# VectorE's row norms, block scales and parts of the maxima written with two tensor operands

## The edit

Each changed operation computes the same values in another form. A constant or a scalar per row becomes a second tensor operand, read with stride 0 from a new 128x3 tile `fixed` or from `rstd`; a copy becomes the maximum of a tensor with itself. Three small memsets fill `fixed` at the start of VectorE's list. The operations on the elements of the blocks (L956, L958, L959), the last two of them with constants, stay as they are.

```diff
--- before.py
+++ after.py
@@ -329,6 +329,7 @@
         phalf = sb("phalf", [P, E])
         ident = sb("ident", [P, P])
         identb = sb("identb", [P, P], BF16)
+        fixed = sb("fixed", [P, 3])
         mask_qk = sb("mask_qk", [P, P], BF16)
         mask_kq = sb("mask_kq", [P, P], BF16)
         ones = sb("ones", [P, P])
@@ -817,9 +818,9 @@
                     dve.wait_ge(a["mt"], i - 1)
                 m = mx[:, g % 2]
                 hi, mid, lo = (mpart[:, g % 2, :, k, :] for k in range(3))
-                link(nc.vector, nc.vector.tensor_scalar(hi, m, -1.0, None, ALU.mult))
+                link(nc.vector, nc.vector.tensor_tensor(hi, fixed[:, 2:3].unsqueeze(2).broadcast_to(m.shape), m, ALU.subtract))
                 link(nc.vector, nc.vector.scalar_tensor_tensor(mrest[:], m, -1.0, hi, ALU.mult, ALU.subtract))
-                link(nc.vector, nc.vector.tensor_copy(mid, mrest[:]))
+                link(nc.vector, nc.vector.tensor_tensor(mid, mrest[:], mrest[:], ALU.max))
                 nc.vector.tensor_tensor(lo, mrest[:], mid, ALU.subtract).then_inc(a["mpart"], 1)
             elif name in ("LN", "NORM"):
                 norm_vector(dve, 2 * B * layer + b, name, b, (ld_x[b], 16) if layer == 0 else (M["acc"], (b + 1) * NB))
@@ -946,9 +947,10 @@
 
             link(nc.vector, nc.vector.tensor_reduce(sc, v.rearrange("p (k c) -> p k c", c=BLK), AX.X, ALU.max,
                                                     apply_absolute_value=True))
-            link(nc.vector, nc.vector.tensor_scalar(sc, sc, 1.0 / 6.0, 1e-12, ALU.mult, ALU.max))
+            tiny, below_one = (fixed[:, k:k + 1].broadcast_to(sc.shape) for k in range(2))
+            link(nc.vector, nc.vector.scalar_tensor_tensor(sc, sc, 1.0 / 6.0, tiny, ALU.mult, ALU.max))
             link(nc.vector, nc.vector.reciprocal(inv, sc))
-            return nc.vector.tensor_scalar(inv, inv, 1.0 - 2.0 ** -24, None, ALU.mult)
+            return nc.vector.tensor_tensor(inv, inv, below_one, ALU.mult)
 
         def binades(v, n, inv, tmp):
 
@@ -1121,8 +1123,8 @@
                 if n:
                     dve.wait_ge(N["xt"], n)
                 for t in range(NB):
-                    ins = nc.vector.tensor_scalar(xn[:, t, :] if to is None else to[:, t, :], xs[:, t, :], mv[:, t, 0:1], rstd[:, t:t + 1],
-                                                  ALU.subtract, ALU.mult)
+                    ins = nc.vector.scalar_tensor_tensor(xn[:, t, :] if to is None else to[:, t, :], xs[:, t, :], mv[:, t, 0:1],
+                                                         rstd[:, t:t + 1].broadcast_to([P, D]), ALU.subtract, ALU.mult)
                 ins.then_inc(N["norm"], 1)
 
         def norm_gpsimd(pool, n):
@@ -1701,6 +1703,8 @@
         def _(dve):
             nc.vector.memset(stA[:, 0].rearrange("p h t -> p (h t)"), 0.0).then_inc(cleared, 1)
             nc.vector.memset(ones[:], 1.0).then_inc(made_w, 1)
+            for k, value in enumerate((1e-12, 1.0 - 2.0 ** -24, 0.0)):
+                link(nc.vector, nc.vector.memset(fixed[:, k:k + 1], value))
             for stage, *step in order:
                 if stage in ("A0", "A1"):
                     attention_vector(dve, int(stage[1]), *step)
```

## What the kernel has to compute

```python
def _layernorm(x, eps=1e-05):
    return (x - mean(x)) / sqrt(var(x) + eps)          # over the last axis

x = x + attention0(_layernorm(x))     # 16 heads of 8, causal softmax, Wqkv and Wout
x = x + moe(_layernorm(x))            # 8 experts, top 2, routing by hyperbolic distance
x = x + attention1(_layernorm(x))     # 16 query heads, one key and value head, rope
x = x + fp4_ffn(_layernorm(x))        # below

def fp4_quant_dequant(x):             # along the last axis, in blocks of 16
    xb = x.reshape(shape[:-1] + (shape[-1] // 16, 16))
    scale = max(abs(xb)) / 6.0
    scale = maximum(scale, 1e-12)
    xn = xb / scale
    return GRID[searchsorted(MID, abs(xn))] * sign(xn) * scale

gate = fp4_quant_dequant(x) @ fp4_quant_dequant(w_gate).T   # 128 -> 352
y = fp4_quant_dequant(x) @ fp4_quant_dequant(w_up).T        # 128 -> 352
out = fp4_quant_dequant(silu(gate) * y) @ fp4_quant_dequant(w_down).T
```

## The kernel as it stood

| what | value |
|---|---|
| median of 3 runs | 710.34 us (710.21 to 712.48) |
| the profiled execution: its time, its span | 713.71 us, 712.0 us |
| busy in the span: PE, DVE, ACT, POOL | 580.1, 483.9, 337.1, 223.5 us |
| row norms into `xn` (L1124, 48 of 128x128): shortest, median, longest | 331, 342, 6926 ns |
| block scales of 128x44, L949 and L951 (8 each): mean | 768 and 720 ns |
| the same lines at 128x32 (4 each): mean | 182 and 181 ns |
| split of the maxima, 128x16 (32 each), L820, L821, L822, L823: mean | 236, 208, 261, 175 ns |
| 0 to 120 us: busy PE, DVE, POOL | 85.14, 91.05, 27.47 us |
| 660 to 690 us: busy PE, DVE, ACT, POOL | 18.23, 29.04, 6.98, 22.31 us |
| first row maxima (L812) start at | 38.59 us |

### Profiler output for the unedited kernel

One profiled execution on the slowest core, in us unless ns is written; L12 is line 12 of the kernel. 1 busy time (PEld: TensorE's weight loads), 2 busy tenths in 40 slices (PEclk: granted clock), 3 DMA queues, 4 the chain that ended last, 5 costly groups with the idle time before them and its releaser, 6 DMA issues.

```text
span 712.0 us, 12837 instructions
## 1 busy us (share of the span) xinstructions
PE 580.1 (81%) x4470; PEld 388.7 (55%) x4470; DVE 483.9 (68%) x1168; ACT 337.1 (47%) x646; POOL 223.5 (31%) x224
## 2 busy tenths in 40 slices
PE   1488799989888568979989499597999999997574
PEld 0244466656555337868968366354555666554344
DVE  7489877777983615756553665867777778557993
ACT  1111576766567534435535133255566666763221
POOL 5222020032233252261345024452021102244764
PEclk9999999999999889999989799889999999999985
DMA  8516688683512121122223012313003110000001
GB/s 250 133 25 157 140 225 180 139 192 66 112 44 61 32 74 49 54 75 64 77 65 110 21 31 83 74 47 92 25 24 92 30 44 26 21 5 1 15 16 29
DMA packets 51294, 53.43 MB, mean 75 GB/s; under 512 B 6975, under 2 KB 44081, under 8 KB 51201
## 3 DMA queue, kind: packets, MB, share of 16 engines
q1 hardware_dynamic: 49185, 48.42, 26.8%
q0 software_dynamic: 2048, 4.20, 2.1%
HBM read 33.56 MB, written 21.10 MB: 77 GB/s over the span
## 4 chain that ended last, share of the span: by engine, by line
PE 38%; DVE 18%; ACT 3%; issue 3%; POOL 2%; DMA 0%; POOLq 0%; SPq 0%; DVEq 0%; ACTq 0%
PE ps L616 6%; PE ps L1230 5%; PE ps L597 4%; PE ps L573 4%; DVE mx L812 3%; PE ps L1218 2%; PE ps L642 2%; ACT pT L699 2%; PE ps L576 1%; PE ps L600 1%; PE ps L1209 1%; DVE xn L1124 1%; PE ps L1211 1%; PE ps L1212 1%; PE ps L1210 1%
## 5 line engine op out<-in xcount | busy, mean ns | idle before, releaser
L812 DVE TENSOR_REDUCE mx<-ps 128x2 f32<-128x1024 f32 (+2 forms) x192 | 195.9, 1041 | 67.2 <-PE ps L576 66.4
L699 ACT ACTIVATE pT<-ps 128x512 f32<-128x512 f32 x320 | 182.8, 596 | 56.2 <-PE ps L600 52.7
L576 PE MATMUL ps<-mask_qk,identb 128*128 128x128 bf16 (+2 forms) x352 | 88.2, 251 | 0.0
L600 PE MATMUL ps<-mask_kq,identb 128*128 128x128 bf16 (+1 forms) x320 | 81.3, 254 | 0.0
L616 PE MATMUL ps<-pT,vA 128*32 128x512 f32 (+3 forms) x1024 | 78.0, 439 | 1.4 <-ACT pT L699 1.4
L573 PE MATMUL ps<-kA,stA 128*128 128x512 bf16 (+3 forms) x256 | 59.1, 312 | 22.2 <-DVE mx L812 21.1
L597 PE MATMUL ps<-stB,kA 128*128 128x512 bf16 (+3 forms) x256 | 61.5, 306 | 11.5 <-ACT pT L699 10.9
L597 PE MATMUL ps<-stB 128*128 128x512 bf16 (+3 forms) x256 | 61.4, 306 | 5.8 <-ACT pT L699 4.4
L573 PE MATMUL ps<-stA 128*128 128x512 bf16 (+3 forms) x256 | 58.8, 311 | 8.9 <-DVE mx L812 5.7
L616 PEld LDWEIGHTS ps<-pT,vA 128*32 128x32 f32 x1024 | 40.0, 110 | 32.4 <-issue 21.6
L1254 ACT ACTIVATE pT<-ps 128x512 f32<-128x512 f32 x46 | 27.4, 596 | 64.0 <-PE ps L1212 63.9
(11 more groups left out here) (295 smaller groups left out, 1127.4 us busy)
## 6 DMA issues: line engine op xcount, KB each, us to landing
stA<-stack_scratch SPq DMA_DIRECT2D x48, 192.0 KB, 3.4
stB<-stack_scratch SPq DMA_DIRECT2D x48, 192.0 KB, 4.1
stack_scratch<-part SPq DMA_DIRECT2D x12, 384.0 KB, 3.2
stack_scratch<-part SPq DMA_DIRECT2D x12, 256.0 KB, 3.2
pairs_scratch<-b1r SPq DMA_DIRECT2D x46, 64.0 KB
pT<-pairs_scratch SPq DMA_DIRECT2D x46, 64.0 KB, 1.9
outs_scratch<-pT SPq DMA_DIRECT2D x46, 64.0 KB, 1.5
w_lo<-w_scratch SPq DMA_DIRECT2D x8, 256.0 KB, 3.9
```

The source lines that it names most:

```text
L576: last = pe.matmul(diagonal, identb[:], mask_qk[:].unsqueeze(1).broadcast_to([P, per, P]), start=False, stop=True)
L600: last = pe.matmul(blocks, identb[:], mask_kq[:].unsqueeze(1).broadcast_to(blocks.shape), start=False, stop=True)
L699: act.activation(dst_, src, ACT.Exp, scale=SCALE).then_inc(a["ex"], 1)
L812: nc.vector.tensor_reduce(mx[:, g % 2, qb, heads[0]:heads[0] + nh], src, AX.X, ALU.max).then_inc(a["maxd"], 1)
```

## On the chip

The edit saved 1.2% of the run time.

| | before | after |
|---|---|---|
| median | 711.29 us (710.21 to 712.48, 4 runs) | 703.18 us (702.34 to 706.05, 4 runs) |
| ratio, 95% interval | | 0.9876 [0.9844, 0.9907] |
| profiled execution: time, span | 713.71, 712.0 us | 703.47, 701.7 us |
| busy DVE, POOL | 483.9, 223.5 us | 475.0, 222.4 us |

The kernel became 8.1 us faster, by the medians. The forecast was 694 us, between 689 and 701 us, so the direction was right and the gain was about half of the 17.4 us that the sum had.

The account below looks back on a forecast made before the run. The prediction took VectorE's waits beside GpSimd to delay TensorE's start in the opening and VectorE to set the FP4 stage's end. Gains of 9 + 7.4 + 1 = 17.4 us, less about 1 us held back, gave 694 us (689 to 701).

Parts of the forecast that it names:

- the 17.4 us that the sum had: Whole kernel: 9 us opening, 7.4 us FP4 stage and 1 us maxima splits, before about 1 us was held back.
- the opening: Kernel start: two-tensor row norms would not wait beside GpSimd's memsets, 6.4 us plus 2.6 us, about 9 us.
- the step that failed: FP4 stage: VectorE's two-tensor operations keep their length beside GpSimd, so norms and block scales give about 7.4 us.
- a way to a slower end: Contended places: two-tensor forms hold GpSimd or each other up, FP4 gain vanishes, about 714 us; slower 0.02.
- the rule: VectorE beside GpSimd: scalar-only operations stretch until GpSimd's instruction ends, operations with two tensor operands keep their length.
- the splits: Splits of the maxima: about 0.06 and 0.09 us of waiting lost each, 32 times, mostly off the path; counted 1 us.
- half of a wait given back: FP4 rounds: scalar-only bit mask (L958) would wait instead, so 2.2 us per full round was cut to 1.1 us.

## Review

### Why the prediction was right in the opening and wrong in the FP4 stage

**The main cause of the gain.** The kernel got faster because the first eight row norms no longer wait for GpSimd's memsets. In the opening, four norms in the scalar-only form ended 0.7 us behind a memset of 6.92 us and took 7.50 us, and the next four took 3.87 us beside two later memsets of 1.8 and 1.9 us; in the two-tensor form both groups take 1.14 us, beside memsets of the same length. TensorE's first work moved from 14.19 to 8.11 us, and the first split of the maxima was done 8.56 us sooner. With only these eight of 64 norms in the new form the kernel took 703.8 us, where the kernel before, run with it, took 713.3 us (ratio 0.987 [0.981, 0.993]; the full change has 0.9876 against its own runs of the kernel before). With all of the change but these eight it took 712.0 us (ratio 0.9983 [0.9963, 1.0003]). With no form changed and GpSimd's memsets held back until the norms were done, it took 702.5 us (0.9846).

**Right: the opening.** The prediction gave 6.4 us to the first four norms and 2.6 us to the next four, 9 us in all. The transposes came 6.08 us earlier and the end of the first split 8.56 us earlier. The lead was not given back later: it stood at 9.16 us at the end of the first attention.

**Wrong: the step that failed.** The prediction said that VectorE's operations with two tensor operands keep their length beside GpSimd, and therefore gave the FP4 stage 7.4 us: 3.1 us from four norms, 3.3 us from three full rounds, 1 us from two mixed ones. The stage gave nothing and even got a little longer. From the last split of the maxima in the second attention to the last sum into x the kernel before took 107.33 us and the kernel after 107.91 us. The two other kernels with the new forms in this stretch took 107.90 and 107.91 us, the two with the old forms there 107.33 and 107.36 us: the new forms cost 0.6 us here. Four norms take 4.27 us where they took 4.20, and the two scale operations of a full round take 1.60 and 0.97 us where they took 1.57 and 0.97. In the trace before, the operations with two tensor operands that kept their length were beside no GpSimd instruction, had one operand in PSUM, had begun first, or were beside a GpSimd operation on a few columns. GpSimd's long instructions in this stage are tensor operations that read SBUF, and VectorE's new forms read two tensors in SBUF, so they wait as the old ones did. The same wait was made in the opening: with 2944 columns of GpSimd's clear made by a tensor subtraction that reads SBUF, the two-tensor norms beside it took 5.97 us instead of 1.14 us, and the kernel 707.8 us. The prediction had named a vanishing FP4 gain, but only as part of a way to a slower end (chance 0.02); the stage's gain did vanish, and the opening's stayed.

The Trainium skill, page "SBUF — State Buffer", section "Who interferes with whom", says just this: "A DVE instruction with two SBUF inputs contends with a GpSimd instruction that reads SBUF, not with one that only writes it". The runs agree on both halves for GpSimd operations on many columns: 5.97 us beside the subtraction, 1.14 us beside a memset. Beside GpSimd operations on 4 columns no wait shows though they read (below), which the section does not set apart. The same section says that VectorE contends with GpSimd where an operation runs in a mode that uses both of its port pairs, which `tensor_scalar` can, and makes no exception there for an instruction that only writes. The 7.50 us beside a memset agrees; no row shows the mode that an instruction ran in.

**Signs that were there before.** Two of the four operations that split the maxima were two-tensor ones already, and one of them did not always keep its length; nor did a small two-tensor comparison in the expert layer. The trace of the kernel before, by line (shortest, median and longest ns, then first and last start), and the timeline of the longest instance, VectorE and then GpSimd:

```profile
L821 DVE SCALAR_TENSOR_TENSOR mrest<-mx,mpart x32: 174/176/1204, 48.3 to 601.1; 128x16 f32<-128x16 f32 x32
L1416 DVE TENSOR_TENSOR r<-r,two x8: 191/192/1076, 181.3 to 300.8; 128x32 f32<-128x32 f32 x8
...
191.79 1.20 DVE L821 SCALAR_TENSOR_TENSOR mrest<-mx,mpart 128x16 f32<-128x16 f32 x1
...
191.70 1.27 POOL L1076 TENSOR_TENSOR w_lo<-w_lo,w_hi 128x512 fp32r<-128x512 f32 x1 [3.21 <-ACT w_hi L1071]
```

A longest of 1204 ns over a median of 176 ns spoke against the rule: begun 0.09 us behind a GpSimd operation that reads SBUF, it ended just behind it. In the full FP4 rounds the large two-tensor product looked immune (0.89 us) because the scalar-only operation in front of it had waited already.

**Wrong, but small: the splits.** The prediction counted 1 us for them. Their means went from 236 and 261 ns to 232 and 261 ns, so nothing to speak of came off. In both traces four of these 64 operations took over 1 us, and each of them ran beside a GpSimd tensor operation on SBUF operands (the rotation of q and k, or the splitting of q). This was not tried alone.

**Wrong: half of a wait given back.** The prediction took half of each full FP4 round's gain off again, because the bit mask behind the scales stays scalar-only and would wait in its turn. That balance never came into play, since there was no gain to give back.

**What stays open.** The profiled execution after is 10.3 us shorter than the one before, while the opening explains 8.6 us. The lead also grew by 2.5 us behind the opening (8.90 to 11.42 us at the last split) in the kernel with no changed form, and fell from 9.57 to 9.21 us in the one with eight changed norms, so it does not follow the forms; what sets it is not known. The kernel before ran between 709.06 and 716.67 us on one chip, at mean granted clocks of 0.958 to 0.937. The kernel with the eight norms put back had its first split at the same place as the kernel before (48.62 and 48.75 us) and still ended with a span of 715.0 against 712.0 us, at 0.941 against 0.948; from 210 to 400 us, where it lost most of that, the granted clock was 0.91 against 0.93. So 2 us in a single pair of profiles is not put down to the change. The subtraction that was put into the opening differs from the memset in its operation and length as well as in reading, and these were not tried apart. What the FP4 stage would give if its waits really went was not tried either.

### What to carry to other kernels

When an instruction on VectorE stretches beside GpSimd, look at what GpSimd's instruction reads and not only at VectorE's form. Here the two-tensor form passed a memset (1.14 us for four norms) and not a long tensor operation that reads SBUF (5.97 us). Before changing forms all over a kernel, find the few places where the wait is on the path; here 8 of 64 norms held all of the gain that could be measured, and letting GpSimd's unhurried memsets wait for them did as well (702.5 us) with no changed operation. And before relying on "this form never waits", look at its longest instance and not at its usual one.

### What was not expected

A GpSimd operation and a VectorE operation that come at the same instant can settle either way. The timeline of the kernel before, VectorE and then GpSimd, where both began at 675.29 us:

```profile
675.29 0.89 DVE L956 TENSOR_TENSOR stA<-w_sb,qs 128x704 f32<-128x704 f32 x1
676.22 1.26 DVE L958 TENSOR_SCALAR stA<-stA 128x704 int32<-128x704 int32 x1
...
675.29 1.81 POOL L969 TENSOR_TENSOR xn<-rq,qs 128x512 f32<-128x512 f32 x1
```

The same place in the kernel after, where GpSimd began 0.01 us earlier:

```profile
664.80 1.79 DVE L958 TENSOR_TENSOR stA<-w_sb,qs 128x704 f32<-128x704 f32 x1
666.63 0.53 DVE L960 TENSOR_SCALAR stA<-stA 128x704 int32<-128x704 int32 x1
...
664.79 1.06 POOL L971 TENSOR_TENSOR xn<-rq,qs 128x512 f32<-128x512 f32 x1
```

Before, VectorE's product took its 0.89 us and GpSimd's 1.06 us became 1.81; then the mask waited in its turn (1.26 us where it takes 0.53 alone). After, GpSimd came first and the product waited (1.79 us). The pair on VectorE takes 2.19 us before and 2.36 us after, so the wait only changed its place. The same happened one such round earlier (at 654.17 us before, 643.38 us after), and these two places hold about 0.3 of the 0.6 us that the stage got longer.

Not every GpSimd operation that reads SBUF held VectorE up. The kernel after, VectorE and then GpSimd, beside a root of 128x4 elements:

```profile
158.92 0.17 DVE L821 TENSOR_TENSOR mpart<-fixed,mx 128x16 bf16<-128x16 f32 x1
159.13 0.17 DVE L822 SCALAR_TENSOR_TENSOR mrest<-mx,mpart 128x16 f32<-128x16 f32 x1
...
158.38 1.01 POOL L1446 TENSOR_TENSOR r<-r,half 128x4 f32<-128x4 f32 x1 [7.57 <-DVE r L1393]
```

Both two-tensor operations began inside the root and kept their 0.17 us. Scalar-only ones did too: in the kernel before, two of 128x704 took 0.53 us each inside an inverse root of 1.85 us (662.22 us). So a GpSimd instruction's length in the timeline is not by itself the length of the wait that it causes.

GpSimd's subtraction on bf16 took 5.09 us for 2944 columns, 1.73 ns each, against 2.27 ns (1160 ns for 512) for its bf16 result from float32 operands in the attention stages.
